# Segment sums of a graph attention kernel: float32 one-hot matmuls against bf16 one-hots with rows cut into three pieces

**Profile.** The page is one execution under the profiler, slowest core; times in us unless marked ns, Lnnn a source line. Parts: engine busy times, 40 slices in busy tenths (PEclk is TensorE's granted clock), DMA queues, the critical chain, the costliest instruction groups (busy, mean ns, idle before and its releaser), DMA issues.

```text
span 19173.3 us, 443234 instructions
## 1 busy us (share of the span) xinstructions
PE 14766.5 (77%) x125646; PEld 12385.2 (65%) x125647; DVE 13051.2 (68%) x45371; ACT 9302.5 (49%) x21561; POOL 7336.0 (38%) x7092
## 2 busy tenths in 40 slices
PE   5977777777745388888856688888886668888887
PEld 3666666666645266666646667777775667777776
DVE  6777777777711166666667777777777777777776
ACT  0177777777723155555523344444443334444444
POOL 0177777777777633333300022222220003222222
PEclk9977777777766655555558855555556875555555
DMA  1000000000089643333336632222224652222222
GB/s 54 1 2 2 2 2 2 2 2 2 2 300 344 208 136 128 129 129 127 128 95 231 229 99 79 78 78 78 78 75 136 234 205 78 78 77 77 78 79 70
DMA packets 878452, 1888.17 MB, mean 98 GB/s; under 512 B 257603, under 2 KB 660419, under 8 KB 752580
## 3 DMA queue, kind: packets, MB, share of 16 engines
q1 hardware_dynamic: 604356, 1465.28, 22.3%
q0 software_dynamic: 272384, 404.21, 8.1%
HBM read 1190.70 MB, written 678.26 MB: 97 GB/s over the span
## 4 chain that ended last, share of the span: by engine, by line
PE 45%; DVE 17%; issue 16%; POOL 8%; DMA 6%; DVEq 4%; ACT 3%; SPq 0%; POOLq 0%; ACTq 0%
PE bank L1805 19%; PE bank L1778 5%; PE bank L1737 5%; POOL arena L667 5%; DMA arena<-tail_one_hots 4%; PE bank L1756 4%; PE bank L1618 3%; POOL sorted_records L655 3%; DVE arena L1071 3%; ACT arena L807 2%; DVEq L1421 2%; DVE type_sum L1344 2%; DVE arena L1407 2%; DVE arena L1081 1%; PE bank L1689 1%
## 5 line engine op out<-in xcount | busy, mean ns | idle before, releaser
L681 POOL DMA_INDIRECT arena<-tail_rows,idx_c x2880 | 2900.8, 1007 | 9450.6 <-PE bank L1805 5793.5
L1805 PE MATMUL bank<-arena 128*128 128x65 f32 x23040 | 5636.1, 424 | 840.3 <-ACT arena L807 663.4
L1805 PEld LDWEIGHTS bank<-arena 128*128 128x128 f32 x23040 | 5139.7, 328 | 1745.4 <-issue 842.4
L807 ACT CAST arena<-arena 128x512 f32<-128x512 bf16 x2880 | 3176.6, 1103 | 3259.0 <-DVE arena L1407 3246.6
L655 POOL DMA_INDIRECT sorted_records<-arena x3232 | 3437.7, 1064 | 1867.4 <-issue 946.7
L1353 DVE CUSTOM_DVE_ANT_0 arena<-bank,arena 128x512 bf16<-128x512 f32 x2880 | 1990.9, 691 | 1982.1 <-PE bank L1778 1863.3
L1737 PE MATMUL bank<-arena 128*128 x34560 | 2118.1, 232 | 1225.1 <-DMA arena<-tail_one_hots 493.3
L1737 PEld LDWEIGHTS bank<-arena 128*128 128x128 bf16 x34560 | 2016.1, 114 | 1327.5 <-issue 1298.3
L722 ACT ACTIVATE arena<-arena 128x98 bf16<-128x98 bf16 x9696 | 2773.8, 373 | 0.0
L761 ACT COPY arena<-bank 128x256 f32<-128x256 f32 x2880 | 1075.1, 373 | 2266.6 <-PE bank L1737 2258.8
L1778 PE MATMUL bank<-lg_rows,pick 24*128 24x512 bf16 x2880 | 1731.5, 602 | 210.2 <-issue 202.4
(11 more groups left out here) (276 smaller groups left out, 17770.7 us busy)
## 6 DMA issues: line engine op xcount, KB each, us to landing
tail_rows<-arena SPq DMA_DIRECT2D x360, 1056.0 KB
arena<-tail_one_hots SPq DMA_DIRECT2D x240, 1024.0 KB, 7.2
arena<-head_one_hots SPq DMA_DIRECT2D x240, 1024.0 KB, 4.8
arena<-tail_lo_rows SPq DMA_DIRECT2D x120, 1024.0 KB
tail_one_hots<-arena SPq DMA_DIRECT2D x120, 1024.0 KB
arena<-head_lo_rows SPq DMA_DIRECT2D x120, 1024.0 KB, 6.8
head_one_hots<-arena SPq DMA_DIRECT2D x120, 1024.0 KB, 4.8
sorted_records<-arena POOLq DMA_INDIRECT x3232
```

Of the source, the lines that this page charges most:

```text
L681: g.indirect_dma_start(out=gin[u * CH + n], out_offset=None, in_=rows_d, in_offset=bass.IndirectOffsetOnAxis(ap=idx_c[u % 2][:, n:n + 1], ...
L807: a.copy(wide, hot[:, n % 2 * R:n % 2 * R + R, :]).then_inc(oex_ready, 1)
L1805: ins = t.matmul(banks[5 + n % 2][:, 0:W0], oex[n % 2 * R + r], gin[u * CH + n][:, r * W0:(r + 1) * W0], start=r == 0, stop=r == R - 1)
```

**Timings so far.**

- three runs, median (lowest to highest): 19195.07 us (19191.83 to 19196.07)
- profiled execution: 19175.01 us, span 19173.3 us
- TensorE matmul busy / weight load busy: 14766.5 us (77%) / 12385.2 us (65%)
- VectorE busy: 13051.2 us (68%)
- ScalarE busy: 9302.5 us (49%)
- GpSimd busy: 7336.0 us (38%)
- granted TensorE clock, mean: 0.637

**Computes.**

```python
def agg(emb):                                   # passes 1 and 2
    a_input = jnp.concatenate([emb[head], emb[tail]], axis=-1)
    h = a_input @ fc_w.T + fc_b
    e = jnp.sum(h * rel_e, axis=-1)
    e = jnp.where(e > 0, e, LEAKY_SLOPE * e)
    m = jax.ops.segment_max(e, head, num_segments=N)
    ex = jnp.exp(e - m[head])
    denom = jax.ops.segment_sum(ex, head, num_segments=N)
    w = ex / denom[head]
    agg_emb = jax.ops.segment_sum(emb[tail] * w[:, None], head, num_segments=N)
    return agg_emb + emb
...
amax = jax.ops.segment_max(alpha, row_f, num_segments=N)      # pass 0, alpha from the edge weights
ex = jnp.exp(alpha - amax[row_f])
denom = jax.ops.segment_sum(ex, row_f, num_segments=N)
a = ex / (denom[row_f] + EPS_SOFTMAX)
out = jax.ops.segment_sum(a[:, None] * xn[col_f], row_f, num_segments=N)
```

**Modification.** The one-hots of the sums stay bf16. In pass 0 the vector engine makes them two groups at a time (`edge_one_hots`) and SyncE stores them to memory; in passes 1 and 2 SyncE loads them, and the vector engine makes none. The weighted rows are used in three bf16 pieces: the first is the upper half of each float32 word read in place (`upper`), the second the upper half of the rest, the third a bf16 tile. ScalarE weighs the rows, one scaled copy for each of the four edges of a group; the vector engine makes the rest and the third piece (`rests`, `third`); TensorE sums twelve bf16 matmuls per group. The pieces of logits and running maxima are also read as upper halves in place, which takes two vector steps fewer per chunk in each of the two chains. The sums of a chunk and the adds that follow run one slot later. GpSimd issues the same gathers as before, from a loop with eight slots.

```diff
+    eoh_d = dram("edge_one_hots", (QG // 2 * P, 2 * R * P), BF16)
...
-        lg = [sb(f"lg{n}", [P, CCOLS]) for n in range(2)]
-        lg_rest = sb("lg_rest", [P, CCOLS])
-        lg_piece = sb("lg_piece", [P, 3 * CCOLS], BF16)
+        lg3 = [sb(f"lg3_{n}", [P, 3 * CCOLS]) for n in range(2)]
+        lg = [view[:, 0:CCOLS] for view in lg3]
...
-            link(g.memset(pick[:], 1.0))
+            link(g.memset(pick[:], 0.0))
             picks = pick[:].rearrange("k (g h) -> k g h", h=P)
-            link(g.affine_select(out=picks, in_=picks, compare_op=ALU.is_ge, fill=0.0, base=0,
-                                 pattern=[[-3, CH], [0, P]], channel_multiplier=1))
-            link(g.affine_select(out=picks, in_=picks, compare_op=ALU.is_ge, fill=0.0, base=2,
-                                 pattern=[[3, CH], [0, P]], channel_multiplier=-1))
...
+        edge_oh = ring(A_HOT, 4, R * P, BF16)
+        row_rest = ring(A_REST, 2, R * W0)
+        row_third = ring(A_THIRD, 2, R * W0 // 2, BF16)
+
+        def upper(view):
+
+            return view.bitcast(BF16).rearrange("p (n two) -> p n two", two=2)[:, :, 1]
+
...
+                    if not first(m, 3):
+
+                        for n in range(4):
+                            pair = (m - 3) * 4 + n
+                            rows = eoh_d[bass.ds(pair * P, P), :]
+                            if p == 0:
+                                sp.wait_ge(hot_ready, pair + 1)
+                                sp.dma_start(rows, edge_oh[n]).then_inc(eoh_out[n], 16)
+                            else:
+                                at_least(sp, g_mm, QG * p + CH * (m - 4) + 2 * n + 2 if not first(m, 4) else 0)
+                                sp.dma_start(edge_oh[n], rows).then_inc(eoh_in[n], 16)
...
-                def widen(m, n):
-
-                    grp = CH * m + n
-                    if n % 2 == 0:
-                        act.wait_ge(hot_ready, GB // 2 + CH // 2 * m + n // 2 + 1)
-                    at_least(act, g_mm, GB + grp - 1 if not first(m, 1) or n > 1 else 0)
-                    hot = head_hot[n // 2 % 2].rearrange("p (c e) -> p e c", e=2 * R)
-                    wide = part(A_OEX + n % 2 * R * P, R * P).rearrange("p (e c) -> p e c", c=P)
-                    a.copy(wide, hot[:, n % 2 * R:n % 2 * R + R, :]).then_inc(oex_ready, 1)
+                def weigh(m, n, u):
+
+                    if n == 0:
+                        act.wait_ge(ex_done, CB + m + 1)
+                    for r in range(R):
+                        row = gin[u * CH + n][:, r * W0:(r + 1) * W0]
+                        ins = a.activation(row, row, ACT.Copy, scale=expo[u % 2][:, n * R + r:n * R + r + 1])
+                    ins.then_inc(weighed, 1)
...
+                    rest, third = (lg3[b][:, k * CCOLS:(k + 1) * CCOLS] for k in (1, 2))
                     dve.wait_ge(lg_step, lg_at(p, m, n))
-                    if not first(m, 1):
-                        dve.wait_ge(rows_mm, CB + m)
-                    v.tensor_copy(p4[:, :, :, 0], l3).then_inc(lg_step, 1)
+                    v.tensor_tensor(rest, lg[b], upper(lg[b]), ALU.subtract).then_inc(lg_step, 1)
                     yield
                     dve.wait_ge(lg_step, lg_at(p, m, n + 1))
-                    v.tensor_tensor(r3, l3, p4[:, :, :, 0], ALU.subtract).then_inc(lg_step, 1)
-                    yield
-                    dve.wait_ge(lg_step, lg_at(p, m, n + 2))
-                    v.tensor_copy(p4[:, :, :, 1], r3).then_inc(lg_step, 1)
-                    yield
-                    dve.wait_ge(lg_step, lg_at(p, m, n + 3))
-                    v.tensor_tensor(p4[:, :, :, 2], r3, p4[:, :, :, 1], ALU.subtract).then_inc(lg_step, 1)
...
-                def heads(m, n):
-
-                    hot = GB + CH * m + n
-                    at_least(dve, oex_ready, hot - 2 if not first(m, 1) or n > 2 else 0)
-                    v.tensor_tensor(head_hot[n // 2 % 2].rearrange("p (c e) -> p c e", e=2 * R),
-                                    head_rep[:].rearrange("p (c e) -> p c e", e=2 * R),
-                                    head_lo[:, bass.ds(m * CCOLS + n * R, 2 * R)].unsqueeze(1).to_broadcast([P, P, 2 * R]),
+                def edge_one_hots(m, n):
+
+                    if not first(m, 1):
+                        dve.wait_ge(eoh_out[n // 2], 16 * m)
+                        dve.wait_ge(g_mm, CH * (m - 1) + n + 2)
+                    v.tensor_tensor(edge_oh[n // 2].rearrange("p (e c) -> p e c", c=P),
+                                    iota_bf[:].unsqueeze(1).to_broadcast([P, 2 * R, P]),
+                                    head_lo[:, bass.ds(m * CCOLS + n * R, 2 * R)].unsqueeze(2).to_broadcast([P, 2 * R, P]),
                                     ALU.is_equal).then_inc(hot_ready, 1)
 
-                def weigh(m, n, u):
-
-                    if n == 0:
-                        dve.wait_ge(ex_done, CB + m + 1)
-                    rows = gin[u * CH + n][:, 0:R * W0].rearrange("p (r c) -> p r c", c=W0)
-                    v.tensor_tensor(rows, rows, expo[u % 2][:, n * R:(n + 1) * R].unsqueeze(2).to_broadcast([P, R, W0]),
-                                    ALU.mult).then_inc(weighed, 1)
+                def rests(m, n, u):
+
+                    grp = CH * m + n
+                    dve.wait_ge(weighed, GB + grp + 1)
+                    at_least(dve, g_mm, GB + grp - 1 if not first(m, 1) or n > 1 else 0)
+                    rows = gin[u * CH + n][:, 0:R * W0]
+                    v.tensor_tensor(row_rest[n % 2], rows, upper(rows), ALU.subtract).then_inc(rest_ready, 1)
+
+                def third(m, n):
+
+                    at_least(dve, g_mm, GB + CH * m + n - 1 if not first(m, 1) or n > 1 else 0)
+                    dve.wait_ge(rest_ready, GB + CH * m + n + 1)
+                    v.tensor_tensor(row_third[n % 2], row_rest[n % 2], upper(row_rest[n % 2]),
+                                    ALU.subtract).then_inc(third_ready, 1)
...
-                            heads(m - lag, n)
+                        if p == 0 and s % 2 == 0 and at.valid(lag):
+                            edge_one_hots(m - lag, n)
                         if s in (3, 4):
                             go(s)
-                        if at.valid(3):
-                            tile = tile_of(m - 3, s)
-                            add(m - 3, s, at.ring(3), tile)
+                        lag, n = (3, s + 1) if s < 7 else (2, 0)
+                        if at.valid(lag):
+                            rests(m - lag, n, at.ring(lag))
+                        lag, n = (3, s - 1) if s else (4, CH - 1)
+                        if at.valid(lag):
+                            tile = tile_of(m - lag, n)
+                            add(m - lag, n, at.ring(lag), tile)
+                        lag, n = (3, s + 1) if s < 7 else (2, 0)
+                        if at.valid(lag):
+                            third(m - lag, n)
                         go(s)
-                        if at.valid(lag):
-                            weigh(m - lag, n, at.ring(lag))
...
+                    cut = lg3[u % 2][:].bitcast(BF16).rearrange("p (k g r two) -> p r two k g", k=3, r=R, two=2)
                     for r in range(R):
                         ins = t.transpose(banks[7][:].bitcast(BF16)[0:3 * CH, r * P:(r + 1) * P],
-                                          lg_piece[:, r * 3 * CH:(r + 1) * 3 * CH], identity_bf[:])
+                                          cut[:, r, 1, :, :], identity_bf[:])
...
-                    pe.wait_ge(oex_ready, GB + grp + 1)
-                    pe.wait_ge(weighed, GB + grp + 1)
+                    if p == 0:
+                        pe.wait_ge(hot_ready, CH // 2 * m + n // 2 + 1)
+                    else:
+                        pe.wait_ge(eoh_in[n // 2], 16 * (CHUNKS * (p - 1) + m + 1))
+                    pe.wait_ge(third_ready, GB + grp + 1)
                     at_least(pe, added, GB + grp - 1 if not first(m, 1) or n > 1 else 0)
                     for r in range(R):
-                        ins = t.matmul(banks[5 + n % 2][:, 0:W0], oex[n % 2 * R + r], gin[u * CH + n][:, r * W0:(r + 1) * W0],
-                                       start=r == 0, stop=r == R - 1)
+                        row = slice(r * W0, (r + 1) * W0)
+                        cuts = (upper(gin[u * CH + n][:, row]), upper(row_rest[n % 2][:, row]), row_third[n % 2][:, row])
+                        for k, cut in enumerate(cuts):
+                            ins = t.matmul(banks[5 + n % 2][:, 0:W0],
+                                           edge_oh[n // 2][:, (n % 2 * R + r) * P:(n % 2 * R + r + 1) * P], cut,
+                                           start=r == 0 and k == 0, stop=r == R - 1 and k == 2)
...
-                        lag, n = (3, s + 1) if s < 7 else (2, 0)
-                        if at.valid(lag):
-                            sums(m - lag, n, at.turn(lag), at.ring(lag))
+                        if at.valid(3):
```

(128 more changed lines are left out.)

**Estimate beforehand.** The prediction took TensorE to bound the head phases, with the vector engine next. Savings of 1220 us in passes 1 and 2 and 260 in pass 0, together 1480 us, gave 17710 us, range 17300 to 18350.

**After the run.** The edit saved 6.9% of the run time.

The changed kernel took 17868.62 us (median of 4 runs, 17859.04 to 17881.92) against 19195.57 us (19191.83 to 19196.22): a ratio of 0.931, 95% interval 0.9293 to 0.9326, 1327 us less. Its profiled span is 17880.2 us. The forecast was 17710 us, with a range of 17300 to 18350 us.

What follows compares the result with a forecast made beforehand.

Steps and rivals of the forecast that it cites:

- The main cause: Head phases: TensorE is the bound, busy 895.59 us of 1000 in pass 1, against 713.75 for the vector engine.
- TensorE's load: Head phases: cheaper bf16 sums take 9.6 us per chunk off TensorE, from 25 busy to 15.5, so it stops being the bound.
- The vector engine as the next bound in passes 1 and 2: Its 19.9 us per chunk is only exchanged, 7.0 out and 6.8 in; saved 5.1 us x 240 = 1220 us.
- a floor of 21.3: Passes 1 and 2: shortest chunk in us, from the vector engine's work with some 1.4 us of issue gaps.
- crossed waits: Passes 1 and 2: waits between engines that bring the chunk from the 21.3 us floor to about 22.8 us.
- The term that was mis-sized: pass 0: Pass 0 head phase: some 19.5 us of vector work, 22.8 us per chunk; saved 2.2 x 120 = 260 us.
- a base of 17.3 us: Pass 0 head phase: the vector engine's busy time per chunk before the change.
- four one-hot steps at 1.1 us: Pass 0: the vector engine still builds one-hots, perhaps in 1.1 us instead of 0.69, value broadcast along the inner axis.
- The way to the slower side: Subtractions reading every second bf16 take twice 424 ns or more, adding 6.8 us per chunk: 20150 us; slower had chance 0.06.
- ScalarE: Head phases: a copy of 1105 ns is exchanged for four small ones, about the same time.
- Transfers: Head phases: the extra 1 MB of transfers per chunk fits, at a transfer share of 0.25.

**Why the prediction was right, and where a term was off.**

- **The main cause, as predicted: the float32 sums had made TensorE the bound.** In the head phase of pass 1 TensorE was busy 895.59 us of 1000. Twelve bf16 matmuls with the same 65 columns take 0.66 to 0.84 us per group where four float32 ones took 1.77 to 1.97. With only that edit made in the kernel before (and constant one-hots) it took 17655.91 us, ratio 0.9194. With only that edit taken back in the changed kernel it took 19277.95 us, ratio 1.0039. The bf16 sums alone bring more than the whole gain; the rest of the change costs 213 us in sum, a loss in pass 0 and a smaller gain in passes 1 and 2.
- **TensorE's load.** Forecast to fall from 25 to 15.5 us per chunk; it fell to 719.54 / 44.5 = 16.2. The sums were put at 8 x 0.7 us and are busy 295.6 / 44.5 = 6.6.
- **The vector engine as the next bound in passes 1 and 2.** The forecast said that its work of 19.9 us is only exchanged (7.0 us out, 6.8 in) and that the chunk goes from 27.9 to 22.8 us. Measured: 19.7 us of work and 22.5 us. The saving of 5.4 us per chunk, 1292 us over both passes, is nearly the whole result. The forecast's idle time was 1.4 us of gaps that no engine explains ("issue"), from a floor of 21.3 that took 19.9 us and not 19.7 as the work, and some 1.5 us of crossed waits, for which it read no row. What the vector engine waited for in 1000 us of pass 1, the largest totals (us in total, times, longest):

```profile
DVE arena L1368 <- PE bank L1802: 51.8, 105, 1.5
DVE lg_in L1318 <- issue: 24.8, 11, 4.0
DVE arena L1450 <- issue: 15.2, 45, 0.6
DVE at_edges L1288 <- PE bank L1815: 10.0, 45, 0.2
```

With the smaller ones this is 1.1 us of issue gaps and 1.4 us of waits for TensorE per chunk. So the sizes came out, the second of them partly by luck. That the vector engine is the bound there is shown by its 88% and by TensorE's wait for the third piece (163.1 us of 1000), and only softly by experiment: without the two subtractions per group, and without TensorE's wait for them, it had 5.0 us less to do in a chunk, and the chunk lost 2.0.
- **The term that was mis-sized: pass 0.** The forecast took 19.5 us of vector work and a chunk of 22.8, saving 260 us. The head phase of pass 0 went from 2957.7 to 2939.8 us, 18 us less. The terms that the forecast itself named, a base of 17.3 us, less 7.0, plus 6.8 and four one-hot steps at 1.1 us, add up to 21.5 and not 19.5; even one-hots at 0.69 us would have made 19.9. Measured are 428.18 / 20.1 = 21.3. With the forecast's own 3.3 us between work and chunk, the right sum gives 24.8 us, which is the measured chunk, and a time of some 17950 us. The slip of 240 us in pass 0 was partly made good by passes 1 and 2, which saved 1292 us where 1220 were forecast, so the total is off by only 159 us: that is luck, and not a better sum.
- **The slow one-hots could have been worked out before.** The old form, with the value broadcast along the outer axis, cost 689 ns for 1024 elements; the new form, with the value standing still along the inner axis, costs 1223. Making one of eight instead took 3.7 us from the vector engine per chunk and 323 us from the kernel. The Trainium skill, "VectorE: DVE Perf Modes", section "Mode 2×_1P — pack two bf16 into one 32-bit read", asks for 16-bit data with a step of one element for two results per cycle; an operand that stands still has not that step. Its section "The TRN2 errata — SBUF-src ops pay a fixed extra latency per instruction" gives a float32 tensor_tensor as (N + 151) / 0.96 ns. The estimate by that page, carried over to this bf16 step, is 1224 ns for 1024 elements one by one and 691 ns for 512 cycles; the traces, with 1223 and 689, agree. No run changed that one operand alone, so the reason rests on this agreement.
- **The way to the slower side did not come.** It had the subtractions that read every second bf16 at twice 424 ns or more. They cost 425 to 429 ns, the same as the weighing with 424.
- **ScalarE.** Four scaled copies of 65 elements came out even with the one copy they replaced, as forecast: 1.05 us from the first to the last, against 1105 ns.
- **Transfers.** The forecast found room for 1 MB more per chunk in pass 0 by a share of 0.25, which is that of pass 1; pass 0 stood at 0.39. The share rose to 0.55 in pass 0 and from 0.25 to 0.45 in pass 1. No wait of TensorE or the vector engine for a transfer is among the largest in either pass, and with all stores left in place pass 0 got faster as soon as one-hot work was taken away.

**What to carry to other kernels.**

When one engine is the bound and its work is made much cheaper, the forecast is the next engine's work per turn plus its idle time, added up for each stage by itself. Here the chunks of passes 1 and 2 lost 5.4 us each and those of pass 0 next to nothing, because in pass 0 the whole change gave the vector engine 4 us more to do; with the bf16 sums alone, pass 0 too had lost 396 us. Before a constant's layout is changed for another engine's sake, look at which operand stands still along the inner axis: the new layout took this step from 689 to 1223 ns.

**What the hardware showed that was not expected.**

**Durations on the vector engine overlap, so counts times means overstate its load.** Neighbours in time on the vector engine, the changed kernel in pass 1: start us, us, engine, line and operation.

```profile
12603.38 0.43 DVE L1427 TENSOR_TENSOR arena<-arena 128x260 f32<-128x260 f32 x1
12603.72 0.28 DVE L1450 SCALAR_TENSOR_TENSOR arena<-arena,fade,bank 128x65 f32 x1
12603.92 0.43 DVE L1433 TENSOR_TENSOR arena<-arena 128x260 bf16<-128x260 f32 x1
12604.26 1.81 DVE L1359 TENSOR_REDUCE type_sum<-arena 128x32 f32<-128x1600 f32 x1
```

The step after a subtraction of 0.43 us starts 0.34 us after it. Sixteen subtractions per chunk add up to 6.8 us by their means, but leaving them out took 5.0 to 5.2 us from the busy time. The forecast priced both what left and what came by the means and so was hardly hurt; the expectation of 16010 us for the kernel without the subtractions, which took 16891.15, was, in part. The Trainium skill, "VectorE: DVE Perf Modes", says in "The DRAIN you can't avoid" that the next operation does not start until the pipe is empty, and that one that is not held starts earlier. The trace agrees with the second of the two.

**A gap once per turn of the rolled loop.** The loop body covers four chunks. The longest pieces of the chain in pass 0 of the changed kernel, start us, us, what:

```profile
7664.49 4.85 issue
7763.52 4.97 issue
7863.02 5.15 issue
7962.26 5.15 issue
8061.74 5.06 issue
```

The pieces come every 99 us, once per four chunks, and cost some 1.25 us per chunk. Before the change they were 2.62 to 2.87 us long, and with only the bf16 sums put into the kernel before 2.64 to 2.81. The changed kernel without the two subtractions, and the one that makes one of eight one-hots, have 4.67 to 5.26 us, and the one with float32 sums put back 4.46 to 4.65. So in pass 0 the longer gap came with the rest of the change and not with the bf16 sums; which part of it does this was not tried. It is worth (5.0 - 2.7) / 4 x 120 = 70 us in pass 0, worked out and not measured.

Pass 1 does not repeat this. There the longest piece of issue time per turn was 3.39 to 3.92 us before, 5.27 to 6.00 with only the bf16 sums, 2.14 to 5.63 after the change and 1.41 to 1.84 with float32 sums put back, so there the longer pieces came with the bf16 sums. A piece belongs to the engine that the chain passes through at that moment, so the two passes need not show the same gap: the vector engine's own idle time ahead of its first logit step of a turn was 1.3 us in pass 1 both before and with only the bf16 sums, and 2.2 to 2.3 us after the change and with float32 sums put back. What sets these lengths is open.
